# Spare matmuls inside each attention beat

### What does this kernel compute?

```python
x = x + xattn(layernorm(x), ctx_1024, pos, pos, Wq, Wkv, Wout, bout)   # 32 x 64 tokens, 256 wide
x = x + ffn(layernorm(x), gate_weight, gate_up_proj, down_proj)
# xattn: 32 heads of 8, axial rope on q and k, softmax over the 64 context rows of the sample
logits = einsum('bqhd,bkhd->bhqk', q, k) * scale
attn = einsum('bhqk,bkhd->bqhd', softmax(logits), v)
return attn @ Wout + bout
# ffn: softmax router, best 4 of 64 experts, weights normalised; each expert silu(gate) * up, then down
```

### What does the change do?

Three calls of the helper are added to each beat of TensorE. Six matmuls go before the first group's values, ahead of the wait for its probabilities, which moves behind the waits for the values' operand and for the previous tile's output. Eight go before the turning of the attention output, into the left half of the queries' bank. Ten go before the output projection, into the bank of the second group's turned probabilities. Nothing reads what they write.

```diff
+        KEEP_VALUES, KEEP_ATTN, KEEP_PROJ = 6, 8, 10
...
             def values(i, p, g):
                 n = i * GROUPS + g
-                pe.wait_ge(prob_ready, n + 1)
                 if g == 0:
                     pe.wait_ge(v_ready, i + 1)
 
                     reached(pe, attn_ready, i)
+                    spare(ps_o, KEEP_VALUES)
+                pe.wait_ge(prob_ready, n + 1)
...
                 if "V" in on:
 
+                    if "A" in on:
+                        pe.wait_ge(q_in, i + 1)
+                        spare(ps_q, KEEP_ATTN)
                     pe.wait_ge(attn_ready, i - 1)
                     reached(pe, expl_ready, i - 2)
                     two_transposes(ps_c[:, 0:256], attn).then_inc(aT_done, 1)
...
                 if "V" in on:
+                    if "B" in on:
+                        pe.wait_ge(prob_ready, (i - 1) * GROUPS + 2)
+                        spare(ps_t[1], KEEP_PROJ)
                     pe.wait_ge(attnT_ready, i - 1)
                     for c in range(2):
                         mm(ps_c[:, 256:512], attnT[:, c, :], wo_sb[:, c, :], start=c == 0, stop=False)
```

### What does the profiler show before the change?

How to read it: one execution, slowest core, us unless ns; L and a number is a source line. 1 busy time by engine, 2 the same in 40 slices (tenths; PEclk the granted TensorE clock), 3 DMA queues, 4 the chain that set the end, 5 groups by cost and what they waited for, 6 DMA issues and landing times.

```text
span 480.0 us, 14760 instructions
## 1 busy us (share of the span) xinstructions
PE 396.3 (83%) x4186; PEld 296.4 (62%) x4186; DVE 317.0 (66%) x1102; ACT 264.2 (55%) x775; POOL 239.7 (50%) x318
## 2 busy tenths in 40 slices
PE   7899988899789899789888469999999999999100
PEld 6576666677557677557667367776666667667000
DVE  4465688757877878878868706565556565655097
ACT  5565656526556556655624126776677677776100
POOL 4533435544575546764525623665556555565300
PEclk9899999659988979997959789999999999999755
DMA  7999932432454321111101258888899888876399
GB/s 202 339 336 337 306 94 109 164 108 90 164 181 142 124 107 39 43 34 46 35 35 58 80 148 241 276 264 267 270 277 271 267 250 237 224 203 190 110 415 357
DMA packets 68143, 89.29 MB, mean 186 GB/s; under 512 B 10741, under 2 KB 60680, under 8 KB 67088
## 3 DMA queue, kind: packets, MB, share of 16 engines
q1 hardware_dynamic: 54944, 64.69, 44.7%
q0 software_dynamic: 7680, 16.93, 9.6%
q10 hardware_dynamic: 5488, 7.28, 4.2%
HBM read 57.07 MB, written 35.98 MB: 194 GB/s over the span
## 4 chain that ended last, share of the span: by engine, by line
PE 31%; DVE 19%; issue 19%; SPq 18%; POOL 5%; DMA 5%; ACT 2%; POOLq 1%; DVEq 0%; ACTq 0%
PE bank L1073 21%; SPq L385 11%; PE bank L1082 4%; PE bank L1110 4%; SPq L374 3%; DVE shared L780 3%; POOL rows_d L443 2%; SPq L286 2%; DVE gu_sb L1049 2%; POOL rstd L428 2%; DMA shared<-rows_d 2%; DVE gu_sb L1057 1%; DVE gu_sb L1053 1%; DMA gu_sb<-res_d 1%; DVE mx L774 1%
## 5 line engine op out<-in xcount | busy, mean ns | idle before, releaser
L1073 PE MATMUL bank<-shared 128*64 128x18 f32 (+2 forms) x2304 | 152.6, 300 | 2.0 <-DVE attn L866 0.8
L499 POOL DMA_INDIRECT res_d<-shared x96 | 94.1, 980 | 76.9 <-ACT shared L685 60.7
L1073 PEld LDWEIGHTS bank<-shared 128*64 128x64 f32 (+1 forms) x2304 | 107.7, 142 | 35.4 <-issue 24.3
L443 POOL DMA_INDIRECT rows_d<-rows,slot_i x64 | 63.4, 991 | 77.8 <-DVE slot_i L914 61.7
L774 DVE TENSOR_REDUCE mx<-bank 128x8 f32<-128x512 f32 x64 | 43.7, 683 | 35.2 <-PE bank L1073 35.2
L671 ACT COPY shared<-gu_sb 128x384 f32 x96 | 48.4, 506 | 28.8 <-DMA ids<-rows_d 14.1
L1015 DVE COPY shared<-bank 128x256 f32<-128x256 f32 x96 | 36.3, 419 | 41.1 <-PE bank L1082 38.5
L1082 PE MATMUL bank<-const,shared 128*128 128x128 f32 x288 | 53.9, 298 | 9.8 <-DMA shared<-rows_d 6.2
L1027 DVE SCALAR_TENSOR_TENSOR hid<-bank,shared,silu 128x96 f32<-128x96 f32 x96 | 30.0, 313 | 35.3 <-ACT silu L678 34.2
L1082 PEld LDWEIGHTS bank<-const,shared 128*128 128x128 f32 x288 | 32.2, 148 | 31.2 <-issue 30.6
L1110 PE MATMUL bank<-const,shared 128*128 128x128 f32 x256 | 43.6, 299 | 8.4 <-DVE shared L780 8.2
(11 more groups left out here) (161 smaller groups left out, 620.6 us busy)
## 6 DMA issues: line engine op xcount, KB each, us to landing
shared<-in_w SPq DMA_DIRECT2D x192, 96.0 KB
rows_d<-blank SPq DMA_DIRECT2D x8, 1560.0 KB, 14.5
shared<-rows_d SPq DMA_DIRECT2D x48, 260.0 KB, 4.0
gu_sb<-in_gu SPq DMA_DIRECT2D x8, 1536.0 KB
gu_sb<-res_d SPq DMA_DIRECT2D x8, 512.0 KB, 12.0
gu_sb<-res_d ACTq DMA_DIRECT2D x8, 512.0 KB, 12.6
out<-gu_sb ACTq DMA_DIRECT2D x8, 256.0 KB, 8.5
x_all<-in_x SPq DMA_DIRECT2D x1, 1792.0 KB, 9.7
```

The source lines that it names most:

```text
L443: g.indirect_dma_start(rows_d, bass.IndirectOffsetOnAxis(ap=slot_i[:, q, k:k + 1], axis=0), rows[:, q, k, :], None).then_inc(scattered[q], 16)
L499: g.indirect_dma_start(res_d, bass.IndirectOffsetOnAxis(ap=xb[:, u // 2, u % 2, COL_DEST:COL_DEST + 1].bitcast(I32), axis=0), yb[:, u % NB ...
L1073: return t.matmul(out, lhsT, rhs, start=start, stop=stop)
```

### How fast was the old version?

| what | before |
|---|---|
| median of three runs | 485.51 us (477.81 to 488.12) |
| the profiled execution's own time, its span | 481.93 us, 480.0 us |
| TensorE matmuls busy | 396.3 us, 83% |
| VectorE busy | 317.0 us, 66% |
| ScalarE busy | 264.2 us, 55% |
| GpSimd busy | 239.7 us, 50% |
| mean granted clock of TensorE | 0.898 |

### What happened to the run time?

New time over old: 1.0061, so slower.

Over 40 runs of each kernel the change takes 483.26 us (median) and the kernel before 481.34 us; the ratio is 1.0061, 95% interval 1.0041 to 1.0081. The change costs some 2.9 us. Ratios here leave out disturbed runs, so a ratio is not the quotient of two medians.

A forecast was written before the change was run, and what follows sets the result against it. It took the chain of VectorE, GpSimd and ScalarE through router and norms, not TensorE, as setting the beat. About 9 us back from the clock less 3 us paid gave 480 us from 485.5, between 471 and 490.

The forecast's parts named there:

- The price of the first beats: Attention's first few beats, where TensorE hardly waits: the spare matmuls cost about 1 us each, some 3 us.
- full beats keep their length: Full-clock attention beats: 1.4 us of added matmuls vanish in waits and slack, so the 14.8 us beat stays.
- the push of 0.9 us: Added matmul time left after the 0.53 us wait for exponentials absorbs its part; it delays the next beat's scores.
- a slack of 1.1 us: Between scores ending near 132.2 and VectorE starting its maximum at 133.38: about 1.1 us, taking up the push.
- less idle time should avoid most, about 9 us back: Attention beats: less TensorE idle time avoids most, not all, clock falls, returning about 9 us of perhaps 12 lost.
- The price of a fall: Attention beats at half clock: worst spell lost 6.5 us, others 1 to 3 us each, perhaps 12 us in all.
- The opposite case: Clock falls as before, spare matmuls take twice as long: 0.6 us on each of 15 beats, 495 us; over 2% slower 0.12.
- The start: The whole kernel's time before the change, from which the forecast began: 485.5 us.

### Why the prediction failed on the direction

The forecast was 480 us from 485.5, a gain of 1%; measured was a loss of 0.6% (ratio 1.0061, 1.0041 to 1.0081), 483.26 us from 481.34. The loss is the spare matmuls' own time in the first beats, and no gain stands against it. In the first beats (a beat is one step of attention's pipeline, with one new tile of 128 tokens) the pipeline isn't full, VectorE waits for TensorE, and what TensorE does more makes the beat longer. With the spare matmuls left out of the first five beats alone the kernel took 0.9993 of the time of before (0.9951 to 1.0035), so those beats hold about 0.7%, 3.3 us. From the sixth beat on the change gains nothing that can be measured, 0.3 us within 2 us either way, though the clock was worth 1.3% there: with 18 spare matmuls in TensorE's long wait instead, the kernel took 0.9872 of the time of before.

- **The price of the first beats was right.** Forecast: some 3 us, about 1 us each. At full clock the traces show 1.42, 1.07 and 0.81 us in three of them (11.71 to 13.13 us, 12.60 to 13.67 us, 13.70 to 14.51 us), 3.3 us together, and leaving the spare matmuls out there gives 3.3 us back. The second figure has an uncertainty of about 2 us, so that the two agree to a tenth is luck.
- **That full beats keep their length was nearly right.** They went from 14.8 to 14.9 us. The forecast set the push of 0.9 us against a slack of 1.1 us ahead of VectorE's first maximum, and read that from one of the loop's two beats. In the other the scores ended near 117.4 us and the maximum began at 118.14 us, 0.7 us of slack; after the change VectorE waits there, 0.56 us for the scores. With twice as many spare matmuls full beats took 15.2 us.
- **The step that failed: "less idle time should avoid most, about 9 us back".** In the ten beats from the sixth on, TensorE's clock fell to half behind three of the eight long waits for the second layernorm's rows after the change, and behind four of the seven before. The spare matmuls stand behind that wait, not in it: they shortened it and the next from 1.2 + 0.5 us or 0.8 + 1.0 us to 0.8 + 0.3 us or 0.7 + 0.4 us, and that was still enough idle time for a fall. With 12 and 6 of them inside these waits there was no fall in the ten beats, which took 148.2 us where they had taken 158.6 us in the trace of before, and 155.7 us with the change. That kernel gained 6 us in all (3.6 to 8.6), so that even the full clock in these beats was worth less than the 9 us.
- **The price of a fall was mis-sized as well.** The forecast counted 1 to 3 us for an ordinary fall and perhaps 12 us for all. Before, an ordinary fall cost 0.7 us: the beat after the slow one was short (17.26 + 13.03 us against two of 14.8 us), because the other engines had gone ahead. With the change a fall costs 1.7 us (17.75 + 13.82 us against two of 14.9 us), since the spare matmuls lie on TensorE's path in both beats. What the trace of the change wins in the ten beats, 2.9 us, is less than the 6.5 us of the one long spell at half clock that the trace of before has (two beats in 36.1 us instead of 29.7) and that of the change has not: the ordinary falls and the full beats took the rest back. Nor does every execution have such a spell: in the trace of a kernel with the attention of before, and spare matmuls added only behind it, the ten beats took 151.2 us with four ordinary falls.
- **The opposite case was the right mechanism at a fraction of its size.** "The clock falls as before and the spare matmuls take twice as long in slow beats": 6, 8 and 10 of them took 0.85, 1.04 and 1.02 us there instead of 0.49, 0.62 and 0.72 us. But that holds in the beats around a fall, not in all 15. The forecast gave no working for the 0.6 us a beat of that case.
- **Instructions that moved are not the cause.** TensorE's program is 166 matmuls longer with the change. With as many put between attention and the experts instead, the kernel took 0.9994 of the time of before (0.9949 to 1.0038).

The start was off too: the median of three runs, 485.51 us, was 4 us above that of 40.

Two things are open. One is why the experts' stage took 2.2 us longer in the one trace of the change than in that of before. The other is whether the spare matmuls of the first beats also hold the clock there: from 22 to 42 us it was 0.52 to 0.91 in six of the seven traces of kernels without them, and full in the seventh and in the two traces with them. If they do, the 3.3 us by the ratio are net of it.

### What carries over to other kernels?

A mean clock is not a time: with the spare matmuls of the change the clock rose from 0.898 to 0.925 and the time rose 0.6%, with twice as many it rose to 0.941 and the time 1.8%, and with 18 in the right wait it rose to 0.946 and the time fell 1.3%. Work that is only there to hold the clock belongs inside the wait behind which the clock falls, sized to that wait, and only in beats that have it; in a pipeline's first beats another engine is the limit than in its full ones. Before a fall of the clock is given a price, look at the beat after it: engines that got ahead meanwhile may give most of it back.

### What did the runs show of the hardware?

- An instruction on TensorE that only increments a semaphore is dear: at one place 104, 126 and 222 in a row held it up for 15.3, 18.7 and 33.6 us, about 0.15 us for each more, while a spare matmul of 128 columns takes 0.06 us.
- TensorE's clock fell although the engine was mostly busy: 1.14 us of idle time in two pieces (0.71 and 0.43 us) stood right ahead of a fall to the level of 0.50, 1.2 GHz, at 89 us. The same two pieces at 119 and 120 us brought none, so a wait of that kind makes a fall possible and doesn't decide it. With about 0.8 us in two pieces (0.57 and 0.20 us, or 0.16 and 0.65 us, and once 0.59 and 0.49 us) there was none in ten beats.
- The spare matmuls' duration follows the clock: 40 in 2.40 us at full clock, 60 ns each, and 20 in 2.29 us at half clock, 115 ns each. The Trainium skill's page "TensorE: Matmul & The Clock Gate" (section "Wait — 56ns, not 53.3ns?") gives 55.6 and 106.7 ns from start to start; the traces agree within 8%.
- With a longer program TensorE made one to four short stops in the experts' loop, 0.2 to 1.1 us each, that no semaphore explains: in seven of eight traces, not in the one with only 72 matmuls more, and not before. Where length alone was tested (166 matmuls moved), they didn't show in the time, within 0.4%.
